# Two loads of x moved forward, and ACT's order of normed rows and a gate tanh, at the start of an audio-tower kernel

## The chip, the cores and the metric

One core of a Trainium2 chip runs the whole kernel. The metric is the device time of one execution in microseconds (us); the time of a kernel is the median of its runs. The engines are PE (TensorE: matmuls, with PEld for its weight loads), DVE (VectorE), ACT (ScalarE), POOL (GpSimd) and SP (SyncE), which here only issues DMAs.

## What is computed

The input x is 16 batches of 375 rows by 128. Per batch three layers follow each other. The first is a gated recurrence over the rows; its gates come from convolutions of width 2:

```python
z = jnp.tanh(conv(W_z, b_z))
f = jax.nn.sigmoid(conv(W_f, b_f))
o = jax.nn.sigmoid(conv(W_o, b_o))
def step(c, zfo):
    zt, ft, ot = zfo
    c = ft * c + (1.0 - ft) * zt
    return (c, ot * c)
```

The second is attention of 8 heads over a layer norm of h: each row sees the rows at 39 fixed distances behind it (0 to 32, and six from 48 to 256), with a bias by offset, and the result is gated and projected. The third is a feed-forward layer of 512 with a top-2 router over 64 experts of limited capacity, also over a layer norm. Both add to h:

```python
h = tok(x)
h = h + attn(_layernorm(h))
h = h + ffn(_layernorm(h))
```

## The kernel before

Each engine has a program of its own, written as a list of small steps, each for one batch `seq[0]` to `seq[15]`. Semaphores tie them together: a step waits for what it reads, and for the readers of the buffer or PSUM bank that it writes. The first and last batches are written out by hand; between them `pipeline` repeats a `turn` in which steps of up to eight batches are interleaved. Odd and even batches use two copies of most buffers, `xT[0]` and `xT[1]` for x among them.

An engine takes its instructions in the order of its list. So the start of the kernel is set by these orders:

- SP (from L253) loads the weights of the convolutions (L256), x of batch 0 (`load_x`, L258 to L261), the other parameters in two parts (L321, L322), and x of batch 1 (L324). It then waits for `pads_zero`, which POOL sets when its buffers of zeros are filled, and clears scratch memory in DRAM with four DMAs (L328, L329): the head of `v_scratch` and the whole of `band_scratch`, for even and for odd batches. It waits for all four (L330), loads x of batches 2 and 3 (L348, L349), and waits for the values of batch 0 to store them (`write_values`).
- `load_x` of batch b waits for `o_mm` of b - 1 or more: for the last convolution of the batch that used the same `xT` buffer before. For batches 0 and 1 there is no such wait.
- PE (from L608) runs z, f, o of batch 0, z and f of batch 1, the turning of h of batch 0 (`turn_h`, which for the first batch also waits for all parameters, `par_in`), o of batch 1, z and f of batch 2, the turning of the normed rows of batch 0 (`turn_x`), k and q of batch 0 (`project`, L426), z of batch 3 (L620), o of batch 2. In `convolve` the first matmul of z waits for x; each step also waits for its bank: z of batch b for the mixin of b - 1, f for the scan `c`, k of batch 0 for `h` of batch 1, whose o shares its bank.
- ACT (from L1014) applies tanh to z and f and o of batches 0 and 1, then for the norm of batch 0 a logarithm and an exponential (`norm1_ln`, `norm1_exp`), then tanh of o of batch 1 (`tanh_o`, L803), the scaled and shifted rows of the norm (`norm1_rows`, L824: three instructions, one per 128 rows), the copy of the turned rows back to SBUF (`norm1_back`, L838), tanh of z and f of batch 2, and the copies of k and q. Where the function's table set changes, `table` writes a table load (L786); `norm1_rows` calls no function that needs one.
- DVE (from L1458) runs the mixin (`recur_in`), the scan (`recur`), h (`recur_out`), the norm's statistics (`stats1`) and its shift (`shift_rows`, which for batch 0 also prepares some constants).
- POOL fills zeros, then builds tables from the parameters (L1650 to L1669), then forms its share of the products of q and k (`local_products`, L1698).

Of the kernel before, what the change touches and what calls it, by code (L numbers as in the profile page):

```python
# [72 lines left out]
def build(nc, x, params, out):  # L73
# [5 lines left out]
    with ExitStack() as ctx:  # L79
# [76 lines left out]
        def home(name):  # L156
            return banks[HOME[name]]
# [74 lines left out]
        def after(eng, s, n):  # L232

            if isinstance(n, int) and n <= 0:
                return
            eng.wait_ge(s, n)
# [4 lines left out]
        seq = [Seq(n, n % 2, n // 2) for n in range(BATCH)]  # L241
# [12 lines left out]
        def _(sp):  # L254
# [3 lines left out]
            def load_x(q_):  # L258

                after(sp, o_mm, q_.b - 1)  # L260
                sp.dma_start(xT[q_.s][:, :], x[q_.b, :, :]).then_inc(x_in[q_.s], 16)  # L261
# [4 lines left out]
            def write_attn(q_):  # L266

                sp.wait_ge(attn_ready, q_.b + 1)
                after(sp, band_in[q_.s], 16 * q_.g)
                for u in range(BPT):  # L270
                    rows = bass.AP(band_dram.tensor, q_.s * BAND + u * BT * BW, [[AW, BT], [128 * BW, TT], [1, SPAN]])
                    sp.dma_start(rows, attn[q_.s][u * BT:(u + 1) * BT, :, 0:SPAN]).then_inc(band_out[q_.s], 16)

            def read_band(q_):

                sp.wait_ge(band_out[q_.s], 16 * BPT * (q_.g + 1))
                after(sp, bandT_mm[1], q_.b)
                sp.dma_start(band[:, :, :], band_rows(q_)).then_inc(band_in[q_.s], 16)

            def write_values(q_):  # L280
                sp.wait_ge(vtok_ready, q_.b + 1)
                after(sp, v2_in[q_.s], 32 * q_.g)
                after(sp, vnear_in[q_.s], 16 * NEAR * q_.g)
                after(sp, vfar_in[q_.s], 16 * q_.g)
                rows = bass.AP(v_dram.tensor, (q_.s * (FPAD + NP) + FPAD) * D, [[D, 128], [128 * D, TT], [1, D]])
                sp.dma_start(rows, vtok[q_.s][:, :, :]).then_inc(vtok_out[q_.s], 16)

            def read_values(q_):

                sp.wait_ge(vtok_out[q_.s], 16 * (q_.g + 1))  # L290
                after(sp, pv_mm[1], q_.b - 1)
                for e in range(2):
                    span = bass.AP(v_dram.tensor, (q_.s * (FPAD + NP) + FPAD - BT) * D + e * WIN,
                                   [[D, WIN], [BT * D, NBLK], [1, WIN]])
                    sp.dma_start(v2[q_.s][e * WIN:(e + 1) * WIN, :, e, :], span).then_inc(v2_in[q_.s], 16)

            def read_near(q_):

                sp.wait_ge(vtok_out[q_.s], 16 * (q_.g + 1))
                after(sp, near_ready, q_.b - 1)  # L300
                for i in range(NEAR):
                    back = bass.AP(v_dram.tensor, (q_.s * (FPAD + NP) + FPAD - FAR[i]) * D, [[D, 128], [128 * D, TT], [1, D]])
                    sp.dma_start(vnear[q_.s][:, i, :, :], back).then_inc(vnear_in[q_.s], 16)

            def read_far(q_):

                sp.wait_ge(vtok_out[q_.s], 16 * (q_.g + 1))
                after(sp, far_ready[4], q_.b - 1)
                back = bass.AP(v_dram.tensor, (q_.s * (FPAD + NP) + FPAD + 128 - FAR[4]) * D,
                               [[D, 128], [128 * D, TT - 1], [1, D]])  # L310
                sp.dma_start(vfar[q_.s][:, :, :], back).then_inc(vfar_in[q_.s], 16)

            def store_out(q_):
                sp.wait_ge(out_ready, q_.b + 1)
                full = 128 * (TT - 1)
                sp.dma_start(out[q_.b, 0:full, :].rearrange("(t p) d -> p t d", p=128),
                             osb[q_.s][:, 0:TT - 1, :]).then_inc(out_stored[q_.s], 16)
                sp.dma_start(out[q_.b, full:N, :], osb[q_.s][0:N - full, TT - 1, :]).then_inc(out_stored[q_.s], 16)

            load_x(Seq(0, 0, 0))  # L320
            sp.dma_start(par[:, cut:PCOLS], params[:, cut:PCOLS]).then_inc(par_in, 16)  # L321
            sp.dma_start(prod[1][:, :, :].rearrange("p c n -> p (c n)")[:, 0:ALLCOLS - PCOLS],  # L322
                         params[:, PCOLS:ALLCOLS]).then_inc(par_in, 16)
            load_x(Seq(1, 1, 0))  # L324

            sp.wait_ge(pads_zero, 1)
            for s in range(2):
# [4 lines left out]
            def turn(at):  # L332
                a0, a3, a4, a6 = at(0), at(3), at(4), at(6)
                if a4:
                    read_far(a4)
                if a0 and not (isinstance(a0.b, int) and a0.b < 2):
                    load_x(a0)
                if a4:
                    write_attn(a4)
                    read_values(a4)  # L340
                    read_band(a4)
                if a3:
                    write_values(a3)
                    read_near(a3)
                if a6:
                    store_out(a6)

            load_x(seq[2])  # L348
            load_x(seq[3])  # L349
            write_values(seq[0])  # L350
            load_x(seq[4])
# [5 lines left out]
            write_values(seq[1])  # L357
            read_near(seq[1])
            pipeline(sp, turn, range(5, 17))
            read_far(seq[13])  # L360
            write_attn(seq[13])
# [415 lines left out]
        def _(act):  # L777
# [6 lines left out]
            def table(name):  # L784
                if loaded[0] != name:
                    act.preload_act_table_set(name)  # L786
                    loaded[0] = name
# [15 lines left out]
            def tanh_o(q_):  # L803
                table(TANH)
                act.wait_ge(o_mm, q_.b + 1)
                A(home("o")[:, 0:N], home("o")[:, 0:N], ACT.Tanh, bias=hbias[:, BO:BO + 1], scale=0.5).then_inc(o_ready, 1)
# [6 lines left out]
            def norm1_ln(q_):  # L813
                table(LOG)
                act.wait_ge(stat_ready, q_.b + 1)
                after(act, shift_ready, q_.b)
                A(rstd[:, :], aside("ht", 0, 2 * TT).rearrange("p (t k) -> p t k", k=2)[:, :, 1], ACT.Ln, bias=eps16[:, 0:1]).then_inc(rstd_ready, 1)

            def norm1_exp(q_):
                table(LOG)  # L820
                act.wait_ge(rstd_ready, 2 * q_.b + 1)
                A(rstd[:, :], rstd[:, :], ACT.Exp, scale=-0.5).then_inc(rstd_ready, 1)

            def norm1_rows(q_):  # L824
                act.wait_ge(shift_ready, q_.b + 1)
                after(act, x_turned, q_.b)
                for t in range(TT):
                    done = A(xrow[:, t, :], home("ht")[:, t * 128:(t + 1) * 128], ACT.Identity,
                             bias=shift[:, t:t + 1], scale=rstd[:, t:t + 1])
                done.then_inc(xrow_ready, 1)  # L830
# [7 lines left out]
            def norm1_back(q_):  # L838
                act.wait_ge(x_turned, q_.b + 1)
                after(act, gate_mm, q_.b - 1)  # L840
                A(xn[q_.s][:, 0:N], home("xb")[:, 0:N], ACT.Copy, scale=-1.0).then_inc(xn_ready, 1)
# [178 lines left out]
            half_forget(seq[1])  # L1020
            norm1_ln(seq[0])
            norm1_exp(seq[0])
            tanh_o(seq[1])
            norm1_rows(seq[0])
            norm1_back(seq[0])
            tanh_z(seq[2])
            tanh_f(seq[2])
# [898 lines left out]
```

## Time and profile before

| | |
|---|---|
| median of 3 runs | 437.19 us (436.45 to 437.37) |
| the profiled execution | 434.99 us |
| its span in the trace | 433.2 us |
| PE busy | 410.9 us (95%) |
| DVE, ACT, POOL busy | 387.0, 323.6, 372.9 us |
| granted clock of PE, mean | 0.994 |

The span runs from the first to the last instruction in the trace; the execution's own time is 1.8 us more. All times of rows are counted from the start of the span. In a timeline a row gives the start, the busy time, the engine and line, the operation, what it writes and reads, how many instructions are merged into it (xN), and in brackets how long its engine sat idle before it and what ended that.

### The profile page before, as it was taken

To read this page: it belongs to the slowest core of one execution; us is meant where nothing else is said; L and a number is where in the kernel's file an instruction comes from. 1 tells how busy PE (TensorE), PEld (TensorE's weight loads), DVE (VectorE), ACT (ScalarE), POOL (GpSimd) and SP (SyncE) were. 2 spreads that over 40 slices of the span, in tenths; PEclk is the share of its full clock that TensorE was granted. 3 is DMA by queue.
4 is the path that set the end of the run, shared out by engine and by line. 5 is a ranking of instruction groups with operands and counts; after the bars stand their busy time and mean duration, and the time that the engine had idled before them with its cause. 6 is when DMAs were issued, how large, how long until landed. Compare 5 with 4: busy or idle time off the path is not lost.

```text
span 433.2 us, 12681 instructions
## 1 busy us (share of the span) xinstructions
PE 410.9 (95%) x4554; PEld 280.3 (65%) x4554; DVE 387.0 (89%) x873; ACT 323.6 (75%) x728; POOL 372.9 (86%) x389
## 2 busy tenths in 40 slices
PE   8789899999999999999999999999999999998884
PEld 5444364776757676776767677676757676766763
DVE  4487999899999999999999999999999999999563
ACT  3756677879687877968687887868788796858773
POOL 7596999999989989898998989898998999997611
PEclk9999899999999999999999999999999999999999
DMA  8330757452726365363726446182734537164500
GB/s 287 130 102 3 196 148 198 103 173 61 200 81 156 107 148 153 81 171 99 196 68 145 145 115 188 50 196 81 170 108 120 164 96 201 41 192 125 143 12 24
DMA packets 78703, 56.08 MB, mean 129 GB/s; under 512 B 28305, under 2 KB 71345, under 8 KB 78513
## 3 DMA queue, kind: packets, MB, share of 16 engines
q1 hardware_dynamic: 78640, 55.28, 47.2%
q8 instruction: 36, 0.59, 0.6%
q14 instruction: 27, 0.21, 0.2%
HBM read 35.56 MB, written 19.70 MB: 128 GB/s over the span
## 4 chain that ended last, share of the span: by engine, by line
PE 78%; DVE 11%; issue 4%; ACT 2%; DMA 2%; POOL 2%; SPq 0%; DVEq 0%; POOLq 0%; ACTq 0%
PE bank L450 20%; PE bank L539 9%; PE bank L516 8%; PE bank L400 6%; PE bank L426 6%; PE bank L401 5%; PE bank L478 5%; PE bank L466 4%; DVE prod L1228 4%; PE bank L458 3%; PE bank L508 2%; PE bank L493 2%; PE bank L418 2%; PE bank L434 2%; PE bank L411 1%
## 5 line engine op out<-in xcount | busy, mean ns | idle before, releaser
L1698 POOL TENSOR_TENSOR prod<-q,k 128x1496 f32<-128x1496 f32 x48 | 144.5, 3028 | 21.8 <-ACT k L852 16.1
L1228 DVE SCALAR_TENSOR_TENSOR prod<-bank,par,k 128x1496 f32<-128x1496 f32 x80 | 140.8, 1766 | 0.0
L450 PE MATMUL bank<-prod,ew 128*32 128x374 f32 x1024 | 87.3, 479 | 1.7 <-ACT gate L859 1.0
L1683 POOL TENSOR_TENSOR fprod<-q,k 128x374 f32<-128x374 f32 (+6 forms) x112 | 80.3, 753 | 0.0
L450 PEld LDWEIGHTS bank<-prod,ew 128*32 128x32 f32 x1024 | 31.3, 109 | 47.1 <-issue 41.1
L953 ACT ACTIVATE hid<-bank,par 128x374 f32<-128x374 f32 x64 | 36.3, 575 | 23.5 <-PE bank L516 21.7
L786 ACT ACT_TABLE_LOAD x40 | 51.3, 1283 | 1.4 <-PEq L1918 0.7
L516 PE MATMUL bank<-x,par 128*128 128x374 f32 x128 | 48.3, 483 | 1.9 <-ACT x L906 1.9
L539 PE MATMUL bank<-par,hid 128*128 128x128 f32 x384 | 47.9, 276 | 0.0
L539 PEld LDWEIGHTS bank<-par,hid 128*128 128x128 f32 x384 | 45.9, 192 | 2.6
L400 PE MATMUL bank<-xT,par 128*128 128x374 f32 x96 | 41.2, 511 | 3.7 <-DMA xT<-x_dram 3.1
L869 ACT ACTIVATE scT<-bank 128x374 f32<-128x374 f32 x48 | 21.9, 483 | 26.0 <-PE bank L450 25.9
L426 PE MATMUL bank<-xn,par 128*128 128x374 f32 x96 | 36.0, 484 | 3.3 <-DVE near L1275 2.6
L401 PE MATMUL bank<-xT,par 128*128 128x374 f32 x96 | 38.4, 482 | 0.0
L1730 POOL TENSOR_TENSOR near<-near 128x384 f32<-128x384 f32 x32 | 32.4, 1012 | 1.9 <-DVE near L1275 1.9
L1730 POOL TENSOR_TENSOR near<-near,far 128x256 f32<-128x256 f32 (+1 forms) x48 | 30.9, 643 | 2.4
L882 ACT ACTIVATE bandT<-bank 128x512 f32<-128x512 f32 x48 | 26.8, 594 | 6.1 <-PE bank L466 6.0
L516 PEld LDWEIGHTS bank<-x,par 128*128 128x128 f32 x128 | 22.4, 190 | 12.7 <-ACT x L906 2.4
L401 PEld LDWEIGHTS bank<-xT,par 128*128 128x128 f32 x96 | 18.5, 193 | 12.3 <-issue 0.6
L466 PE MATMUL bank<-par,band 128*128 128x128 f32 x192 | 26.2, 273 | 0.2 <-DVE osb L1391 0.2
L478 PE MATMUL bank<-v,bandT 128*32 128x32 f32 x1536 | 26.1, 238 | 0.0
L478 PEld LDWEIGHTS bank<-v,bandT 128*32 128x32 f32 x1536 | 23.4, 127 | 3.0 <-issue 2.9
(119 smaller groups left out, 876.8 us busy)
## 6 DMA issues: line engine op xcount, KB each, us to landing
band<-band_scratch SPq DMA_DIRECT2D x16, 768.0 KB, 5.2
band_scratch<-attn SPq DMA_DIRECT2D x64, 180.4 KB, 3.0
vnear<-v_scratch SPq DMA_DIRECT2D x48, 192.0 KB, 2.9
v<-v_scratch SPq DMA_DIRECT2D x32, 192.0 KB, 4.1
v_scratch<-vtok SPq DMA_DIRECT2D x16, 192.0 KB, 3.0
xT<-x_dram SPq DMA_DIRECT2D x16, 187.5 KB, 3.4
vfar<-v_scratch SPq DMA_DIRECT2D x16, 128.0 KB, 3.3
out_dram<-osb SPq DMA_DIRECT2D x16, 128.0 KB
```

The lines of the kernel that those rows point to most:

```text
L400: mm(dst, P("conv", 2 * g * D, (2 * g + 1) * D), xT[q_.s][:, 0:N], start=True, stop=False)
L401: mm(dst, P("conv", (2 * g + 1) * D, (2 * g + 2) * D), xT[q_.s][:, 1:N + 1], start=False, stop=True).then_inc((z_mm, f_mm, o_mm)[g], 1)
L426: mm(home(what)[:, 0:N], weights, xn[q_.s][:, 0:N], start=True, stop=True)\
L450: done = mm(home(f"s{c}")[32 * g:32 * g + 32, lo:N], ew[:, c * CW + j, :], src[:, j, lo:N], start=first or only, stop=last or only)
L478: done = mm(home("pv")[BT * u:BT * (u + 1), t * D + i:(t + 1) * D:PAIRS], bandT[t][:, i * 128 + u * BT:i * 128 + (u + 1) * BT], pair, star ...
L516: mm(home(f"up{f}")[:, 0:N], P("up", f * 128, (f + 1) * 128), x2[:, 0:N], start=True, stop=True)\
L539: done = mm(home("dn")[:, t * D:(t + 1) * D], hid[:, f, t * 128:(t + 1) * 128], P("down", f * D, (f + 1) * D), start=(f == 0), stop=(f == ...
L786: act.preload_act_table_set(name)
L1228: v.scalar_tensor_tensor(bass.AP(prod[c][:, :, :].tensor, part * N, [[CW * N, 128], [PARTS * N, w], [1, N]]), home("q")[:, 0:N].unsqueeze( ...
L1683: last = g.tensor_tensor(fprod[:, i, o:N], q[q_.s][:, o:N], k[q_.s][:, KPAD:KPAD + N - o], ALU.mult)
L1698: g.tensor_tensor(bass.AP(prod[c][:, :, :].tensor, part * N, [[CW * N, 128], [PARTS * N, w], [1, N]]), q[q_.s][:, :].unsqueeze(1).broadcas ...
L1730: g.tensor_tensor(near[:, 0, t0:TT, :], near[:, 0, t0:TT, :], term, ALU.add).then_inc(acc_added[i], 1)
```

## The change

Three edits. On SP, x of batch 1 is loaded straight behind x of batch 0, ahead of the two parameter loads, and x of batch 2 straight behind the parameter loads, ahead of the wait for POOL's zeros and of the scratch clearing; its wait for `o_mm` goes with it. (The test in `turn` is adapted to that; `turn` is only called for later batches.) On ACT, `norm1_rows` of batch 0 stands ahead of `tanh_o` of batch 1; the table load that goes with that tanh moves with it.

```diff
             load_x(Seq(0, 0, 0))
+            load_x(Seq(1, 1, 0))
             sp.dma_start(par[:, cut:PCOLS], params[:, cut:PCOLS]).then_inc(par_in, 16)
             sp.dma_start(prod[1][:, :, :].rearrange("p c n -> p (c n)")[:, 0:ALLCOLS - PCOLS],
                          params[:, PCOLS:ALLCOLS]).then_inc(par_in, 16)
-            load_x(Seq(1, 1, 0))
+            load_x(Seq(2, 0, 1))
 
             sp.wait_ge(pads_zero, 1)
...
-                if a0 and not (isinstance(a0.b, int) and a0.b < 2):
+                if a0 and not (isinstance(a0.b, int) and a0.b < 3):
                     load_x(a0)
...
-            load_x(seq[2])
             load_x(seq[3])
             write_values(seq[0])
...
             norm1_ln(seq[0])
             norm1_exp(seq[0])
+            norm1_rows(seq[0])
             tanh_o(seq[1])
-            norm1_rows(seq[0])
             norm1_back(seq[0])
```

## Rows read from the trace of the kernel before

**Rows 1.** Windows: stretch, length, busy PE, PEld, DVE, ACT, POOL, clock, DMA share, GB/s
```profile
120.00:400.00 280.00, 277.77 (x3303) 193.20 (x3292) 269.93 (x603) 218.63 (x503) 256.04 (x256) 1.00 0.49 130
```

**Rows 2.** Chain of waits over the start: start, length, what held it
```profile
9.28 4.85 DMA band_scratch<-attn
...
14.15 2.33 DMA xT<-x_dram
```

**Rows 3.** Timeline of PE, 0 to 23 us
```profile
8.30 0.79 PE L401 MATMUL bank<-xT,par 128*128 128x374 f32 x2
9.96 0.90 PE L400 MATMUL bank<-xT,par 128*128 128x374 f32 x2 [0.86 <-DMA xT<-x_dram]
...
12.57 0.49 PE L411 MATMUL bank<-par,h 128*128 128x128 f32 x3
...
13.53 0.79 PE L401 MATMUL bank<-xT,par 128*128 128x374 f32 x2
16.52 0.90 PE L400 MATMUL bank<-xT,par 128*128 128x374 f32 x2 [2.20 <-DMA xT<-x_dram]
...
19.14 0.49 PE L418 MATMUL bank<-par,xrow 128*128 128x128 f32 x3
20.30 1.50 PE L426 MATMUL bank<-xn,par 128*128 128x374 f32 x4 [0.66 <-ACT xn L841]
21.86 0.87 PE L400 MATMUL bank<-xT,par 128*128 128x374 f32 x2
```

**Rows 4.** Timeline of POOL, 9 to 32 us
```profile
9.50 0.24 POOL L1651 TENSOR_SCALAR se<-par 128x39 f32<-128x39 f32 x1 [1.66 <-DMA prod<-params_dram]
...
22.57 8.95 POOL L1698 TENSOR_TENSOR prod<-q,k 128x1496 f32<-128x1496 f32 x3 [5.72 <-ACT q L846]
```

**Rows 5.** Timeline of SP, 1 to 26 us
```profile
1.66 0.42 SPq L321 DMA_DIRECT2D par<-params_dram  x1
...
7.88 0.34 SPq L328 DMA_DIRECT2D v_scratch<-v  x1
...
25.83 0.38 SPq L286 DMA_DIRECT2D v_scratch<-vtok  x1
```

**Rows 6.** All loads of x (line L261): from issue to landing
```profile
DMA to landing us min/median/max: 2.3/3.4/7.3
```

**Rows 7.** Timeline of DVE, 8 to 19 us
```profile
8.57 0.55 DVE L1181 SCALAR_TENSOR_TENSOR mixin<-ft,bank 128x374 f32<-128x374 f32 x1 [2.04 <-ACT ft L801]
...
14.06 0.53 DVE L1181 SCALAR_TENSOR_TENSOR mixin<-ft,bank 128x374 f32<-128x374 f32 x1
14.68 0.94 DVE L1188 TENSOR_TENSOR_SCAN cell<-bank,mixin 128x374 f32<-128x374 f32 x1
15.80 0.16 DVE L1212 SCALAR_TENSOR_TENSOR shift<-bank,rstd 128x3 f32<-128x3 f32 x1 [0.19 <-ACT rstd L822]
...
17.66 0.55 DVE L1195 SCALAR_TENSOR_TENSOR h<-bank,cell 128x374 f32<-128x374 f32 x1 [0.53 <-ACT bank L806]
```

**Rows 8.** Timeline of ACT, 15 to 21 us
```profile
15.56 0.20 ACT L822 ACTIVATE rstd<-rstd 128x3 f32<-128x3 f32 x1
15.79 1.28 ACT L786 ACT_TABLE_LOAD   x1
17.08 0.55 ACT L806 ACTIVATE bank<-bank,hbias 128x374 f32<-128x374 f32 x1
17.55 1.15 ACT L828 ACTIVATE xrow<-bank,shift,rstd 128x128 f32<-128x128 f32 x3
19.67 0.48 ACT L841 ACTIVATE xn<-bank 128x374 f32<-128x374 f32 x1 [0.96 <-PE bank L418]
```

**Rows 9.** Windows of PE alone: stretch, length, busy, granted clock, DMA share, GB/s
```profile
44.00:50.00 6.00, 4.66 (x17) 0.72 0.89 199
```

**Rows 10.** Timeline of PE, 45 to 47 us
```profile
45.34 1.25 PE L426 MATMUL bank<-xn,par 128*128 128x374 f32 x2 [2.59 <-DVE near L1275]
```

## The prediction, made before the changed kernel was run

> **What bounds the kernel now.** I read the slices of the busy table first, then the chain of waits over the start, then the timelines of SP, TensorE (PE), VectorE (DVE), ScalarE (ACT) and GpSimd (POOL) over the first 24 us, line by line. Numbers of batches are those of `seq` (0 to 15); z, f and o of a batch are its three convolutions.
>
> From 120 to 400 us PE is busy for 277.77 of 280 us [rows 1]: the loop is a queue of PE work with nearly no hole in it, so time taken off ahead of it should come off the end, and nothing in the change is in the loop. The start is another matter. Its chain runs from the second clearing of `band_scratch`, issued at 9.28 us and landed 4.85 us later, to the load of x for batch 2, issued at 14.15 and waited for during 2.33 us [rows 2]. Only then does z of batch 2 run (16.52), after PE has stood idle for 2.20 us; before z of batch 1 it stood idle for 0.86 us, for x of batch 1, which was queued behind both parameter loads [rows 3]. So two loads of x hold up PE, each of them queued on SP behind something that the convolutions don't need.
>
> What the start must reach is k and q of batch 0: POOL's long chain of products starts on q at 22.57 after an idle time of 5.72 us [rows 4], and from there no engine waits for anything that has a clock time of its own. I therefore follow each edit up to k of batch 0 (20.30, [rows 3]).
>
> **x of batch 1 ahead of the parameters.** It takes the issue slot of the first parameter load, at 1.66 [rows 5]. Even with the longest landing of any x load, 7.3 us [rows 6], it is there at 8.96. z of batch 1 then waits only for o of batch 0, ahead of it on PE (8.30 + 0.79 = 9.09, [rows 3]), and for its bank, which the mixin of batch 0 frees at 8.57 + 0.55 = 9.12 [rows 7]. I take 9.17 in place of 9.96: **-0.79 us** for all that follows without another wait. h of batch 0 is turned at 12.57 - 0.79 = 11.78 [rows 3]; it needs all parameters. Those landed at 9.50 [rows 4]; with 187.5 KB of x put ahead of them in the same queue they land at most when x did before, at 9.96, since the bytes up to there are the same. Cover 1.8 us. POOL's tables slip by the same 0.46 us, under the idle time of 5.72.
>
> So the stretch from z of batch 1 to its mixin moves as a whole: the mixin from 14.06 to 13.27, ending 13.80, the scan from 14.68 to 13.89, ending 14.83 [rows 7]; o of batch 1 from an end of 13.53 + 0.79 = 14.32 to 13.53 [rows 3]; the second exponential of the norm (L822) from 15.56 to 14.77 [rows 8]; the shift from 15.80 to 15.01, ending 15.17 [rows 7].
>
> **x of batch 2 ahead of the scratch clearing.** `load_x` for batch 2 waits on SP until o of batch 0 is done, 9.09. Queued behind that wait now stand the four clearing DMAs, which began at 7.88 [rows 5]. They begin once x is issued, which I take at 0.44 us (0.42 for the issue at 1.66): at 9.56, 1.68 us later, and land by 14.13 + 1.68 = 15.81. Nobody waits for them but SP: its next instruction is x of batch 3 (below), and the first write of values to scratch, at 25.83 [rows 5]. x of batch 2 is issued at 9.12; landings of x take 2.3, 3.4 or 7.3 us (least, median, longest, [rows 6]), so it is there at 11.4, 12.5 or 16.4. The longest was x of batch 1 itself with both parameter loads ahead of it; here only their last part is ahead, so I take 11.4 to 12.5. z of batch 2 then waits for the bank that the mixin of batch 1 frees at 13.80, and runs at 13.85 in place of 16.52. f follows; the scan has freed its bank at 14.83, before z is through. By the rows z and f take 19.14 - 16.52 = 2.62 us to the turning of x, so PE is free for that at 16.47.
>
> **Normed rows ahead of tanh o on ACT.** In the kernel before, ACT goes from the exponential to a table load (15.79, 1.28 us), tanh o of batch 1 (17.08), and the three row instructions (17.55 to 18.70) [rows 8]. Now the rows come first: at the shift's end 15.17 + 0.05 = 15.22, through at 16.37. The table load hid the shift; that costs 0.2 us and is in the sum. The turning then runs at 16.47 (rows and PE are ready within 0.1 us) and is done 0.53 us later, at 17.0 [rows 3, 8]. But ACT is now in the table load, 16.38 to 17.66, then tanh o 17.66 to 18.21; the copy back starts 0.47 us behind it, as the rows did before (17.55 - 17.08), at 18.13, ends 18.61, and k can run 0.15 us after that (20.30 against 20.15), at 18.76. The other wait of k is its bank, freed by h of batch 1: tanh o starts 0.58 us later than before, so h runs 17.66 + 0.58 = 18.24 and ends 18.79 [rows 7]. That is the later one. **k of batch 0 at 18.85 in place of 20.30: -1.45 us.** The cover of each wait against the other is under 0.1 us.
>
> Of this the loads alone give 1.17: the rows at 17.55 - 0.79 = 16.76, through at 17.91, turning 17.97, copy back 18.50, k at 19.13. The reordering alone gives nothing, since PE is not free for the turning before 19.14. Together with the loads it gives the other 0.28.
>
> A rule that speaks against moving tanh behind the rows: between the exponential's end (15.76) and the tanh (17.08) the trace has 1.32 us, the load itself being 1.28 [rows 8]. The Trainium skill (ScalarE: Activation LUTs, What ACT_TABLE_LOAD costs) states that a drain of about 1.38 us comes on top, some 2.66 us for each change of table. By that rule tanh o would start at 19.04 here, h would end at 20.17, and k would run at 20.2, a gain of 0.1. The trace shows no such drain at this load.
>
> **What carries to the end.** From k on, all of it moves by 1.45: POOL's products to 21.12, z of batch 3 from 21.86 to 20.41 [rows 3, 4]. The one thing with a time of its own is x of batch 3: issued behind the clears at 15.81, landed at 18.1 or 19.2 by the least and the median landing; cover 1.2 to 2.3 us. The sum is made against the profiled execution: 434.99 (span 433.2 and 1.8 around it) less 1.45 is 433.5. That execution is 2.20 below the median of the runs shown, 437.19, which I can't explain from the trace; the difference should hold at either level, so the median becomes **435.7**.
>
> **Rivals.**
>
> *x of batch 3 late (slower).* SP can't issue it before the clears have landed. If it takes the 7.3 us of [rows 6] it lands at 23.1, and z of batch 3, o of batch 2 and the values behind it on PE stand until then: 1.25 us later than before, 438.4. It costs from 20.41 on and makes the kernel slower from 21.86 on. For it: the clears finish later now. Against: nothing is queued ahead of it by then, and x of batch 2, issued under the same conditions, took 2.33 us [rows 2]. Chance 0.08.
>
> *x of batch 2 late, so that the change doesn't do what it says.* The clears follow straight behind it on the queue. If it landed at 16.4, z would run as late as before and the time would stay at 437.1. It decides from 13.85 on. Against: the queue ahead of it is almost empty at 9.12. Chance 0.09.
>
> *The clock.* PE's granted clock had a mean of 0.72 from 44 to 50 us [rows 9]; with the lower level at 0.5 (1.2 GHz) that is 0.28 x 6 / 0.5 = 3.4 us at it. It came after PE had stood idle for 2.59 us [rows 10]. That took half of 3.4, 1.7 us, from PE's work, with the dense work right behind it. After the 2.20 us idle before z of batch 2 it didn't fall: the pair of matmuls behind it takes 0.90 us, as the one at 9.96 does [rows 3], and not the 1.25 of a pair at 45.34 [rows 10]. The change takes that hole away, but leaves one of 18.85 - 17.0 = 1.85 us before k, and the hole of 2.59 is only moved. If one more stretch at the low level comes, the gain is eaten: -1.45 + 1.7, 437.4, chance 0.11. If the stretch at 46 us falls away with the shift, the gain is 3.1 and the time 434.1, chance 0.05.
>
> *A drain at the table load.* 437.1, worked out from the mechanism above with k at 20.2; chance 0.03. That is the page's rule.
>
> **How the numbers follow.** Forecast 435.7, with a gain between 1.1 and 1.6: chance 0.64. Faster by over 0.2% (0.87 us, about what a measurement of this kernel can tell from no change): 0.64 + 0.05 = 0.69. Within 0.2%: 0.09 + 0.11 + 0.03 = 0.23. Slower: 0.08. The runs of the kernel before lie 0.9 us apart. The range reaches from just above the case without the low clock to the cases in which the gain is lost: 434.3 to 437.2.
>
> **What would show each step.** In the profile of the changed kernel: z of batch 1 near 9.2 with no wait for x; z of batch 2 near 13.9, released by the mixin and not by a DMA; clears landed near 15.8; ACT's rows at 15.2 ahead of a table load of 1.28; k of batch 0 near 18.85 with about 1.9 us of idle ahead; POOL's products at 21.1; the dense stretch of PE from about 48 on; the span near 431.8. Wrong is the forecast if k comes early and the dense stretch doesn't (then something between 22 and 49 us has a time of its own), or if a DMA still ends the wait before z of batch 2 or 3.

## The result, and the profile of the changed kernel

The changed kernel takes 433.86 us (median of 11 runs, 433.25 to 435.08), the kernel before beside it 436.52 (11 runs, 434.65 to 437.37): a ratio of 0.9951 with a 95% interval of 0.9935 to 0.9967, so 0.5% faster. The forecast was 435.7 from 437.19, a gain of 1.45 us. The ratio gives 2.1 us, the two medians differ by 2.7. The profiled executions differ by only 1.5: span 431.7 against 433.2. The range on record was 434.3 to 437.2: 437.19 times the ratio is 435.05, inside it, while the median of 433.86 itself lies under it. Where these differences come from is the main question below.

TensorE (PE) over the start, as in [rows 3]; start, busy time, what it is, and in brackets the idle time before it and what ended it:

```profile
9.36 0.87 PE L400 MATMUL bank<-xT,par 128*128 128x374 f32 x2 [0.16 <-DVE mixin L1181]
...
11.95 0.49 PE L411 MATMUL bank<-par,h 128*128 128x128 f32 x3
...
14.12 0.87 PE L400 MATMUL bank<-xT,par 128*128 128x374 f32 x2 [0.42 <-DVE mixin L1181]
...
16.70 0.49 PE L418 MATMUL bank<-par,xrow 128*128 128x128 f32 x3
19.04 1.52 PE L426 MATMUL bank<-xn,par 128*128 128x374 f32 x4 [1.84 <-DVE h L1195]
20.51 0.87 PE L400 MATMUL bank<-xT,par 128*128 128x374 f32 x2
```

In this stretch no wait of PE is ended by a DMA any more. z of batch 1 runs at 9.36 (9.96 before) and z of batch 2 at 14.12 (16.52), each released by the mixin; the normed rows are turned at 16.70 (19.14), and k of batch 0 runs at 19.04 (20.30), released by h of batch 1.

ACT, as in [rows 8]:

```profile
14.95 0.21 ACT L822 ACTIVATE rstd<-rstd 128x3 f32<-128x3 f32 x1
15.38 1.16 ACT L828 ACTIVATE xrow<-bank,shift,rstd 128x128 f32<-128x128 f32 x3 [0.23 <-DVE shift L1212]
16.56 1.28 ACT L786 ACT_TABLE_LOAD   x1
17.86 0.55 ACT L806 ACTIVATE bank<-bank,hbias 128x374 f32<-128x374 f32 x1
18.33 0.47 ACT L841 ACTIVATE xn<-bank 128x374 f32<-128x374 f32 x1
```

The rows stand ahead of the table load; they wait 0.23 us for the shift, which the load hid before. The load takes 1.28 us and the tanh follows 0.02 us behind it. The drain that the Trainium skill puts on top (ScalarE: Activation LUTs, What ACT_TABLE_LOAD costs) is not there in this trace either.

POOL and SP, as in [rows 4, 5], and the landings of all x loads, as in [rows 6]:

```profile
11.28 0.24 POOL L1651 TENSOR_SCALAR se<-par 128x39 f32<-128x39 f32 x1 [3.43 <-DMA prod<-params_dram]
...
21.34 8.95 POOL L1698 TENSOR_TENSOR prod<-q,k 128x1496 f32<-128x1496 f32 x3 [2.62 <-ACT q L846]
```

```profile
1.19 0.89 SPq L261 DMA_DIRECT2D xT<-x_dram  x2
...
9.23 0.33 SPq L261 DMA_DIRECT2D xT<-x_dram  x1
9.60 0.43 SPq L329 DMA_DIRECT2D v_scratch<-v  x1
...
16.54 0.35 SPq L261 DMA_DIRECT2D xT<-x_dram  x1
```

```profile
DMA to landing us min/median/max: 2.3/3.4/4.5
```

POOL's products start at 21.34 (22.57 before). But the parameters landed at 11.28, not at 9.96 at most as I had said: 1.8 us later than before. And x of batch 3, which waits for the clears, was issued at 16.54, not 15.81. Both covers held, with 0.67 us left for the parameters before the turning of h at 11.95.

PE's clock around 46 us, as in [rows 9] (stretch, length, busy, granted clock, DMA share, GB/s), and the matmul behind the hole there, as in [rows 10]:

```profile
44.00:50.00 6.00, 5.76 (x49) 1.00 0.90 199
```

```profile
44.11 0.90 PE L426 MATMUL bank<-xn,par 128*128 128x374 f32 x2 [2.59 <-DVE near L1275]
```

The hole is as long as before, but the clock did not fall behind it.

### The profile page after: what moved, and what is told of

Read it like the earlier page. It is cut to its first block, busy times and chain, and to the rows that moved or that the text cites. A ratio compares the mean times of both kernels' runs of the same rounds, so it can differ in the third digit from the quotient of the medians.

```text
span 431.7 us, 12681 instructions
## 1 busy us (share of the span) xinstructions
PE 409.7 (95%) x4554; PEld 279.5 (65%) x4554; DVE 385.6 (89%) x873; ACT 323.7 (75%) x728; POOL 373.1 (86%) x389
## 4 chain that ended last, share of the span: by engine, by line
PE 77%; DVE 12%; issue 4%; ACT 3%; POOL 2%; DVEq 0%; POOLq 0%; ACTq 0%
PE bank L450 19%; PE bank L539 9%; PE bank L516 8%; PE bank L426 6%; PE bank L400 6%; PE bank L401 5%; DVE prod L1228 5%; PE bank L478 5%; PE bank L466 4%; PE bank L458 3%; PE bank L508 2%; POOL prod L1698 2%; PE bank L493 2%; PE bank L418 2%; PE bank L434 2%
## 5 line engine op out<-in xcount | busy, mean ns | idle before, releaser
L400 PE MATMUL bank<-xT,par 128*128 128x374 f32 x96 | 40.5, 503 | 1.2 <-ACT vtok L877 0.6
L401 PE MATMUL bank<-xT,par 128*128 128x374 f32 x96 | 38.0, 477 | 0.0
```

Source lines behind the costliest of these rows:

```text
L400: mm(dst, P("conv", 2 * g * D, (2 * g + 1) * D), xT[q_.s][:, 0:N], start=True, stop=False)
L401: mm(dst, P("conv", (2 * g + 1) * D, (2 * g + 2) * D), xT[q_.s][:, 1:N + 1], start=False, stop=True).then_inc((z_mm, f_mm, o_mm)[g], 1)
```

## Experiments: the parts one by one

**Only the reordering on ACT.**

```diff
             norm1_exp(seq[0])
+            norm1_rows(seq[0])
             tanh_o(seq[1])
-            norm1_rows(seq[0])
```

> Only the reordering on ACT. My theory (k of batch 0 sets the time): no gain. The turning of the normed rows cannot run before z and f of batch 2 are through, 19.14 us in the kernel before, so k of batch 0 stays at 20.30 and the span at 433.2 within 0.3. A rival, that the order on ACT itself is worth time because tanh o stands in the way of the rows, wants k of batch 0 earlier by 0.3 us or more and the time below the kernel before by as much.

Measured: ratio 0.9998 (0.9980 to 1.0017), span 433.5. In its timeline of PE, f of batch 2 still ends right ahead of the turning:

```profile
16.81 0.90 PE L400 MATMUL bank<-xT,par 128*128 128x374 f32 x2 [2.13 <-DMA xT<-x_dram]
19.43 0.49 PE L418 MATMUL bank<-par,xrow 128*128 128x128 f32 x3
20.58 1.50 PE L426 MATMUL bank<-xn,par 128*128 128x374 f32 x4 [0.67 <-ACT xn L841]
```

x of batch 2 landed 0.3 us later in this execution, and all behind it is 0.3 later; from z of batch 2 to k it is 3.77 us, against 3.78 before [rows 3]. The reordering alone gives nothing.

**Only the two loads** (the change without its last hunk).

> Both loads of x moved, ACT's order as before. My theory: k of batch 0 at about 19.2 (the working on record gave a gain of 1.17 of 1.45 for the loads; z of the first batches began 0.1 later in the changed kernel than worked out, so about 1.0 of the 1.26 measured), time about 0.2 to 0.3 us above the changed kernel. Rival (ACT's order carries half or more): k at 19.7 or later.

Measured: ratio 0.9961 (0.9943 to 0.9980), span 432.1. PE:

```profile
14.29 0.87 PE L400 MATMUL bank<-xT,par 128*128 128x374 f32 x2 [0.41 <-DVE mixin L1181]
18.31 0.55 PE L418 MATMUL bank<-par,xrow 128*128 128x128 f32 x3 [1.26 <-ACT xrow L828]
19.52 1.49 PE L426 MATMUL bank<-xn,par 128*128 128x374 f32 x4 [0.66 <-ACT xn L841]
```

Now PE waits 1.26 us for the rows behind tanh o. From z of batch 2 to k it takes 5.23 us, against 4.92 in the changed kernel: the reordering is worth 0.31 with the loads, where 0.28 was worked out. In its own time k is at 19.52, 0.3 later than I expected; 0.18 of that is a start that ran later (z of batch 1 at 9.54, in the changed kernel at 9.36). Four of its twelve executions have a mean clock of 0.991 and lie at 435.81 to 436.04, the other eight at 433.80 to 434.30.

**Only x of batch 1.**

```diff
             load_x(Seq(0, 0, 0))
+            load_x(Seq(1, 1, 0))
...
-            load_x(Seq(1, 1, 0))
```

> Only x of batch 1 ahead of the parameters. My theory: z of batch 1 runs 0.6 us earlier, but x of batch 2 still lands behind the clearing, near 16.5, and k of batch 0 stays near 20.3: no gain, the idle time of TensorE before z of batch 2 grows from 2.2 to about 2.9 us. Rival (the clock): if the longer hole makes the granted clock fall behind it, some executions are slower than the kernel before, by up to 1 us. It also shows whether x ahead of the parameters is what made them land later (9.5 us before, 11.3 in the changed kernel): with that cause they land near 11 here too.

Measured: ratio 1.0023 (1.0005 to 1.0041), slower. PE and POOL:

```profile
17.45 0.90 PE L400 MATMUL bank<-xT,par 128*128 128x374 f32 x2 [3.62 <-DMA xT<-x_dram]
20.07 0.49 PE L418 MATMUL bank<-par,xrow 128*128 128x128 f32 x3
21.22 1.50 PE L426 MATMUL bank<-xn,par 128*128 128x374 f32 x4 [0.66 <-ACT xn L841]
```

```profile
11.10 0.24 POOL L1651 TENSOR_SCALAR se<-par 128x39 f32<-128x39 f32 x1 [3.25 <-DMA prod<-params_dram]
```

I expected no gain, and it loses 0.9 us at k. The parameters land at 11.10 here as well, so it is x of batch 1 ahead of them that makes them late. The clears behind them on the queue are late too, and with them x of batch 2, which still stands behind the clears here (issued at 15.09, before at 14.15 [rows 2]). The rival, the clock, came true beside it: nine of the twelve executions have a mean clock of 0.991 or less and take 437.25 to 438.85, so the ratio holds more than the later k.

**Only x of batch 2.**

```diff
             load_x(Seq(1, 1, 0))
+            load_x(Seq(2, 0, 1))
...
-            load_x(seq[2])
```

> Only x of batch 2 ahead of the clearing. My theory: z of batch 2 runs when the mixin of batch 1 has freed its bank, near 14.6 in place of 16.5, but the normed rows are ready only at 18.7, behind tanh o on ACT, so the turning runs at 18.76 in place of 19.14: k of batch 0 0.4 us earlier, near 19.9. Rival (TensorE's own queue is what counts): a gain of 1.9 us, that of z of batch 2. If the hole of 2.2 us before z of batch 2 was what made the clock fall in some executions of the kernel before, the times of this kernel spread less than those of the kernel before and their median gains more than the 0.4 us, up to 1.5.

Measured: ratio 0.9993 (0.9973 to 1.0013), median 435.54 against 436.57. PE:

```profile
10.46 0.90 PE L400 MATMUL bank<-xT,par 128*128 128x374 f32 x2 [0.73 <-DMA xT<-x_dram]
15.24 0.87 PE L400 MATMUL bank<-xT,par 128*128 128x374 f32 x2 [0.41 <-DVE mixin L1181]
19.26 0.55 PE L418 MATMUL bank<-par,xrow 128*128 128x128 f32 x3 [1.26 <-ACT xrow L828]
20.47 1.49 PE L426 MATMUL bank<-xn,par 128*128 128x374 f32 x4 [0.66 <-ACT xn L841]
```

From z of batch 1 to k it is 10.01 us, against 10.34 before: a gain of 0.33, where 0.4 was worked out, and not the 1.9 of the rival. In this execution x of batch 1 landed later (z of batch 1 at 10.46), which took it away again. What was expected of the clock was borne out in part: the median fell by 1.0 us, but the times spread no less than before, 434.81 to 438.85. Ten executions lie at 434.81 to 436.05, but two, at 437.60 and 438.85, have a mean clock of 0.991 and 0.989, although the hole of PE before z of batch 2 is only 0.41 us here.

The parts don't add up: at k of batch 0 nothing, a loss of 0.9 and a gain of 0.3 by themselves, 1.3 together. Each alone leaves PE waiting for what another one moves.

## Experiments: the clock

A hole is idle time of PE here, and a fall is a stretch at the lower of PE's two clock levels, 1.2 in place of 2.4 GHz. The executions of the kernel before that ran beside all these experiments are 72, each with its mean granted clock. I split them at 0.992: 37 have 0.992 or less, at 436.57 to 437.82, median 437.02; 35 have 0.993 or more, median 435.25. The second group is not of one kind: 25 lie at 434.71 to 435.70 and ten at 435.98 to 436.47, and the mean clock does not tell these apart (0.993 to 1.000 in both). It also counts falls wherever they stand: the profiled execution before has 0.994 with 0.72 from 44 to 50 us, that of the changed kernel 0.996 with 1.00 there and 0.91 from 420 to 430 us.

Of 17 executions of the changed kernel none has 0.992 or less. Two have 0.993, at 434.50 and 435.08 us, against 0.994 to 0.997 and at most 434.35 us for the others, so a fall in the start of these two is not ruled out. Compared at 0.993 or more, the gain is about 435.25 - 433.86 = 1.4 us. That leaves some 0.7 of the 2.1 us of the ratio to the half of the executions of the kernel before that have one more stretch at the low clock; both are estimates, since the groups come from several comparisons. Four kernels look for the place of that stretch.

**Useless matmuls in the hole before z of batch 2** (kernel before).

```diff
+            for _ in range(4):
+                mm(banks[6][:, 0:256], P("conv", 0, 128), P("conv", 0, 256), start=True, stop=True)
             convolve(seq[2], 0, ("z", seq[1]), head=True)
```

> The kernel before, with four matmuls of no use (weights of the convolution against themselves, into a free bank, about 1.7 us) on TensorE ahead of z of batch 2, where it stands idle for 2.2 us. Nothing on the path moves: k of batch 0 stays at 20.3. Theory (the second half of the measured gain is the clock: in half of its executions the kernel before has a mean clock of 0.992 or less and takes 437.1, in the other half 435.25, since the clock falls after the hole before z of batch 2): nearly all executions have 0.993 or more, the median falls to about 435.3, a gain of 0.3%. Rival (the stretch at the low clock is somewhere else): half of the executions stay at 437, the median at 436.5.

Measured: ratio 0.9977 (0.9961 to 0.9992), median 435.16; all 12 executions have 0.993 or more. More work on PE, and the kernel is faster by 1.0 us: the clock falls behind this hole, and, as far as the mean clock tells, not in these twelve, where it is filled. k is at 20.71 in the profiled execution, so nothing on the path was shortened, and that execution still has the fall at 46 us (0.72 from 44 to 50 us). Three of the twelve lie at 436.09 to 436.19, like the ten above, so what sets those apart is not settled by this.

**Useless matmuls in the later hole** (kernel before, five of them ahead of `project(seq[1], "g", ...)`).

> The kernel before, with five such matmuls (about 2.1 us) ahead of the gate projection of batch 1, in the hole of 2.6 us at 42.7 us. Theory: no execution has the low clock at 46 us any more, but that stretch costs only about 0.3 us at the end, since VectorE's products are next; half of the executions still fall behind the earlier hole: two groups, near 435 and near 437, median within 0.5 of the kernel before. Rival of the prediction on record (a stretch at 46 us costs 1.7 us at the end): the median falls by a good part of 1.7.

Measured: ratio 0.9996 (0.9978 to 1.0014); six executions at 434.87 to 435.53 and six at 436.37 to 437.31. Its profiled execution is of the second kind. PE, timeline and windows:

```profile
16.65 1.07 PE L400 MATMUL bank<-xT,par 128*128 128x374 f32 x2 [1.96 <-DMA xT<-x_dram]
17.52 1.45 PE L401 MATMUL bank<-xT,par 128*128 128x374 f32 x2
18.77 1.45 PE L400 MATMUL bank<-xT,par 128*128 128x374 f32 x2
20.02 1.11 PE L401 MATMUL bank<-xT,par 128*128 128x374 f32 x2
20.96 0.49 PE L418 MATMUL bank<-par,xrow 128*128 128x128 f32 x3
22.12 1.50 PE L426 MATMUL bank<-xn,par 128*128 128x374 f32 x4 [0.66 <-ACT xn L843]
```

```profile
18.00:20.00 2.00, 2.00 (x4) 0.50 0.00 0
...
44.00:50.00 6.00, 5.56 (x29) 1.00 0.61 143
```

Here the fall is seen: behind the hole two of the four pairs of z and f take 1.45 us in place of 0.79, at half clock (1.2 GHz), and from z to k of batch 0 it takes 5.47 us in place of 3.78 [rows 3], 1.7 more. At 44 to 50 us the clock is full, as the fillers were to do; that is worth little. For want of that second fall its mean clock is 0.995 at 436.48 us, although it has the fall in the start: some of the ten executions at 436 us above may be of this kind, and the fall in the start then is more frequent than one in two.

**x of batch 1 alone, once more, for a trace with the fall.**

> The kernel with only x of batch 1 moved once more, for its trace: nine of its twelve executions had a mean clock of 0.991 or less. If this execution is one of those (span about 435.5), theory: the low clock begins behind the hole before z of batch 2, near 16 to 20 us, lasts some 3.4 us, and k of batch 0 is later by 1 us or more. Rival: it lies elsewhere, behind the hole at 43 us or at the end.

One execution, 438.61 us, mean clock 0.992. Windows of PE:

```profile
16.00:18.00 2.00, 0.44 (x1) 0.65 0.54 177
18.00:20.00 2.00, 2.00 (x4) 0.50 0.00 0
20.00:22.00 2.00, 2.00 (x4) 0.50 0.00 0
22.00:24.00 2.00, 1.55 (x5) 0.64 0.00 0
```

The hole before z of batch 2 was 3.17 us long here, and from z to k it takes 6.65 us, 2.9 more than before: the low clock lasts longer than in the execution with the later hole filled. k runs at 24.21, 3.0 us later than in the first profiled execution of this kernel, where no fall followed a hole of 3.62 us.

**Useless matmuls in both holes of the changed kernel** (three ahead of k of batch 0, five in the later hole).

> The changed kernel with three such matmuls in its hole of 1.84 us ahead of k of batch 0 and five in the hole of 2.6 us before the gate projection of batch 1. Theory: k stays at 19.04; no execution with 0.993 or less; median 433.5 to 433.8, 0 to 0.3 below the changed kernel. Rival: the fillers run into the work behind them and cost up to 0.5 us.

Measured: ratio 0.9951 (0.9933 to 0.9969), median 434.13, no execution of nine under 0.997. That is not below the changed kernel, which has 433.86 above and 434.10 beside the next one. k is at 19.62 in the profiled execution, not at 19.04, since the first convolution began at 5.53. So filling the holes that are left gains nothing that these runs can tell.

## Experiments: what sets the end

In the profiled executions the span ends at nearly the same distance behind the start of POOL's products on q of batch 0 (the column on the right is the granted clock of PE in that stretch):

| kernel | POOL's products | span | difference | clock 44 to 50 |
|---|---|---|---|---|
| before | 22.57 | 433.2 | 410.6 | 0.72 |
| reordering alone | 22.86 | 433.5 | 410.6 | 0.72 |
| x of batch 1 alone | 23.50 | 434.0 | 410.5 | 0.72 |
| x of batch 2 alone | 22.75 | 433.0 | 410.3 | 1.00 |
| both loads | 21.79 | 432.1 | 410.3 | 1.00 |
| changed | 21.34 | 431.7 | 410.4 | 1.00 |
| before, later hole filled | 24.39 | 434.7 | 410.3 | 1.00 |

The five other profiled executions fit in: 410.6 where the clock from 44 to 50 us is 0.72 (the hole before z of batch 2 filled, and the kernel below with k in a bank of its own), 410.3 to 410.4 where it is 1.00. So a shift of the start carries to the end whole, and a stretch at the low clock at 46 us costs 0.2 to 0.3 us, not the 1.7 that I gave it. A part of why it costs so little stands in the changed kernel, where PE runs at full clock there and then waits for DVE (first the kernel before, then the changed one):

```profile
53.86 0.81 PE L450 MATMUL bank<-fprod,ew 128*32 128x374 f32 x8
```

```profile
50.56 1.47 PE L450 MATMUL bank<-prod,ew 128*32 128x374 f32 x16 [0.68 <-DVE prod L1228]
51.84 0.81 PE L450 MATMUL bank<-fprod,ew 128*32 128x374 f32 x8
```

The next matmuls, at 53.86 and 51.84, lie 2.02 us apart, 1.23 of which are the shift of the start, so 0.8 us of the fall is left there. At the turning of h (L411) near 92 us, 92.43 before and 90.89 in the changed kernel, 0.3 is left. Which waits take up the rest in between was not followed.

That the end follows the start of POOL's products points to a version that takes k and q further forward.

**k of batch 0 in a bank of its own** (in `project`, and read from there in `copy_k`; the later turning of the band, which uses that bank, now waits for this copy), and the copy back ahead of tanh o:

```diff
+                dst = banks[6] if what == "k" and is_first(q_) else home(what)
...
-            project(seq[0], "k", ("o", seq[1]), head=True)
+            project(seq[0], "k", head=True)
...
-            convolve(seq[2], 2, ("k", seq[0]))
+            convolve(seq[2], 2, ("o", seq[1]))
...
             norm1_rows(seq[0])
-            tanh_o(seq[1])
+            table(TANH)
             norm1_back(seq[0])
+            tanh_o(seq[1])
```

> The changed kernel, and k of batch 0 goes to a bank of its own (bank 6, free until the band of batch 0 is turned), so that it doesn't wait for h of batch 1; on ACT the copy back of the normed rows stands ahead of tanh o of batch 1, right behind the table load. Theory (the end lies about 412.7 us behind k of batch 0, whatever moves k): k at about 18.5 in place of 19.04, the span at about 431.3 if the first convolution starts at the same time, the time 0.3 to 0.5 below the changed kernel. Rival: POOL and VectorE wait for the copies of k and q, which stand behind tanh of o, z and f on ACT; then k comes early and the end doesn't, and the time is that of the changed kernel within 0.1.

> The changed kernel once more, to stand beside the other on the same chip. Theory: median 433.7 to 434.3, and nearly all executions at a mean clock of 0.993 or more, against half of those of the kernel before. Rival (the difference in clock between the two kernels was chance): as many executions at 0.992 or less as in the kernel before.

Measured: 0.9935 (0.9915 to 0.9955), median 433.57, for this one; 0.9946 (0.9928 to 0.9965), median 434.10, for the changed kernel. The six executions of the one (433.43 to 434.02) all lie under the six of the other (434.03 to 434.34), which puts it 0.5 us ahead; the two intervals overlap. Its PE:

```profile
14.48 0.87 PE L400 MATMUL bank<-xT,par 128*128 128x374 f32 x2 [0.41 <-DVE mixin L1184]
...
18.75 1.53 PE L427 MATMUL bank<-xn,par 128*128 128x374 f32 x4 [1.18 <-ACT xn L842]
20.86 0.87 PE L400 MATMUL bank<-xT,par 128*128 128x374 f32 x2 [0.59 <-DVE mixin L1184]
```

k is at 18.75, where 18.5 was expected, 4.27 us behind z of batch 2, against 4.92 in the changed kernel; POOL's products start 6.70 behind it (21.18), against 7.22. So 0.65 is won at k, and 0.52 at POOL, since the copies of k and q stand behind three tanh on ACT. None of the six executions of the changed kernel in this comparison had a mean clock under 0.994, and six of the eleven of the kernel before had 0.992 or less.

## Why the prediction was right, and where it was not

- *A start set by k and q of batch 0, and a shift that carries to the end whole.* Right; the table above and the five executions named below it show it.
- *z of batch 1 and 2 released by the mixin.* Right, 0.2 to 0.3 us later than worked out: the first convolution started at 5.27 (5.16 before), and behind a mixin PE starts 0.14 to 0.15 us later, where I had taken 0.05.
- *k at 18.85, -1.45 us.* It was 19.04, -1.26, for the same small terms. The limit was the one named, h of batch 1 behind the table load. That the profiled executions differ by 1.5 us all the same, near the 1.45 forecast, is luck: 1.2 of it is the shift of POOL's products, and 0.3 is the fall at 46 us, which the execution of the changed kernel happens not to have. The 2.1 us of the ratio lie above the 1.1 to 1.6 that had the chance of 0.64.
- *Loads alone 1.17, reordering alone nothing, 0.28 together with the loads.* Borne out: counted from each execution's first convolution, k comes 15.14 us behind it before, 14.07 with the loads and 13.77 with both, so 1.07 and 0.30.
- *The parameters land at most at 9.96, since the bytes up to there are the same.* Wrong: 11.28. The seven profiled executions with x of batch 1 ahead have 10.8 to 11.3, the five others 9.5 to 10.1. The bytes were the same and their rate was not: from 4 to 6 us the core's DMA engines moved 389 GB/s before and 254 in the changed kernel, at nearly the same busy share; in the seven it was 231 to 291, in the five 357 to 405 (stretch, length, clock, share, GB/s; first before, then changed):

```profile
4.00:6.00 2.00, 1.00 0.99 389
```

```profile
4.00:6.00 2.00, 1.00 0.97 254
```

  It stayed under cover, and the clears' end with it. Why two x loads together move so slowly was not tried.
- *Two prices of the low clock.* 1.7 us was right in the start, where PE's work is on the path to k (1.7 in one execution, 2.9 in another with a longer stretch), and wrong at 46 us, where it was worked out: 0.2 to 0.3 reach the end. So the case with the chance of 0.05 came true in the profiled execution, the stretch at 46 us gone with the shift, and its gain was 1.5 and not 3.1.
- *"The difference should hold at either level."* This is the step that failed. I saw that the profiled execution lay 2.20 us under the median and left it unexplained. That distance was the thing to ask about: about half of the executions of the kernel before, or more, run k behind a stretch at the low clock. The rival I gave the clock was that the change might bring one more stretch (0.11); that it might take one away from the hole it closes was not in the cases. By the groups above it is some 0.7 of the 2.1 us of the ratio; filling the hole alone gave 1.0 (ratio 0.9977, 0.9961 to 0.9992). The profiled execution, in which the hole was not followed by a fall, had made me take it as harmless.

What stays open: in which executions the clock falls. Holes of 1.96 us (kernel before with the later hole filled) and 3.17 us were followed by a fall, and holes of 2.20 [rows 3] and 3.62 us were not. The kernel with both loads, whose longest hole in the start is 1.26 us, had four of twelve executions at 0.991; that with x of batch 2 alone had two; the changed kernel with a hole of 1.84 had none at 0.992 or less in 17 and two at 0.993. The place of the falls in these was not seen. Open too is what lengthens the ten executions of the kernel before at 436 us.

## What to carry to other kernels

Where a profiled execution lies clearly below the median, compare the mean clocks of the executions before taking its trace as the common case: closing a hole ahead of PE work that others wait for can be worth more than the time by which that work comes forward (here 2.1 us by the ratio, for 1.26 at k). A mean clock says that there was a fall, not where: only a trace shows the place and so the price. Follow an edit of a prologue to the one event from which the steady queue starts, and count the shift of that event; parts that look like separate gains may be worth nothing one by one. When a load is moved ahead on a queue, what is behind it can slip by more than its bytes (here 1.8 us, where 0.46 was worked out).

## What was not expected

The first convolutions can take longer: in the second profiled execution of the changed kernel the first pair starts at 5.52 and takes 1.16 us, in the first one 5.27 and 0.79, and its span is 432.3 in place of 431.7. Its row in the timeline of PE:

```profile
5.52 1.16 PE L400 MATMUL bank<-xT,par 128*128 128x374 f32 x2
```

The granted clock of that stretch reads 1.00 in the profile, so the rows don't show that it is a fall; the cause is open.

And useless matmuls made the kernel before faster by 0.23%, with k of batch 0 no earlier (20.71 against 20.30 in the profiled executions).
